# A scatter stage in which ScalarE, not VectorE, normalises the tokens

**Profile.** How to read it: one execution, slowest core, us unless ns; L and a number is a source line. 1 busy time by engine, 2 the same in 40 slices (tenths; PEclk the granted TensorE clock), 3 DMA queues, 4 the chain that set the end, 5 groups by cost and what they waited for, 6 DMA issues and landing times. The chain is left out here.

```text
span 1152.2 us, 12242 instructions
## 1 busy us (share of the span) xinstructions
PE 1012.4 (88%) x3980; PEld 511.5 (44%) x3980; DVE 780.5 (68%) x1208; ACT 572.0 (50%) x1023; POOL 40.3 (3%) x54
## 2 busy tenths in 40 slices
PE   1887889999589878759999999899999999979997
PEld 1333334444356657633444443344444434445564
DVE  4333444443689653889989899998876599856632
ACT  3444343221589531355555555546656656636564
POOL 0000000000010020100000000000000020010100
PEclk9999999999899887869999999999999999999999
DMA  8999999995352486400000000000000989247885
GB/s 284 419 421 420 418 417 421 420 380 196 95 175 109 146 304 217 170 19 1 1 1 1 1 1 0 1 1 1 0 1 0 320 168 215 59 165 292 295 307 184
DMA packets 80286, 202.85 MB, mean 176 GB/s; under 512 B 7077, under 2 KB 25413, under 8 KB 72038
## 3 DMA queue, kind: packets, MB, share of 16 engines
q1 hardware_dynamic: 73926, 186.28, 43.1%
q0 software_dynamic: 6304, 15.86, 6.1%
HBM read 141.30 MB, written 18.87 MB: 139 GB/s over the span
## 5 line engine op out<-in xcount | busy, mean ns | idle before, releaser
L1705 PE MATMUL late_psum<-att_z,keep_x 128*128 128x512 f32 x1024 | 455.3, 600 | 16.8 <-DVE att_z L1527 11.6
L1513 ACT ACTIVATE att_z<-rows_r_rows,attn_token 128x2048 f32<-128x2048 f32 x127 | 265.8, 2095 | 201.1 <-PE late_psum L1705 201.1
L1527 DVE SCALAR_TENSOR_TENSOR att_z<-att_z,attn_token,masked_mask 128x2048 f32<-128x2048 f32 x127 | 297.1, 2345 | 43.5 <-ACT att_z L1513 42.1
L1705 PEld LDWEIGHTS late_psum<-att_z,keep_x 128*128 128x128 f32 x1024 | 191.9, 191 | 262.6 <-issue 233.0
L426 PE MATMUL gcn_acc<-gcnp_cols,gcnp_y 128*128 128x512 f32 x512 | 229.4, 605 | 43.8 <-DMA gcnp_cols<-in_adjT 23.9
L426 PEld LDWEIGHTS gcn_acc<-gcnp_cols,gcnp_y 128*128 128x128 f32 x512 | 97.2, 193 | 175.4 <-issue 171.3
L344 ACT ACTIVATE gcnp_rows<-gcnp_rows 128x1344 f32<-128x1344 f32 (+7 forms) x56 | 75.8, 1353 | 148.8 <-DMA gcnp_rows<-in_adj 148.4
L388 DVE TENSOR_SCALAR masked_mask<-gcnp_cols 128x2048 uint8<-128x2048 f32 x64 | 77.1, 1222 | 20.3 <-DMA gcnp_cols<-in_adjT 20.3
L1536 DVE TENSOR_SCALAR att_lower<-att_z,attn_token 128x2048 uint8<-128x2048 f32 x64 | 82.2, 1286 | 6.5
L1914 ACT ACTIVATE mlp_hT<-late_psum,mlp_bias 128x64 f32<-128x64 f32 x256 | 56.3, 329 | 36.9 <-PE late_psum L2050 36.5
L1962 DVE COPY mlp_rows<-late_psum 128x256 f32<-128x256 f32 x64 | 26.8, 423 | 53.2 <-PE late_psum L2041 52.9
(11 more groups left out here) (306 smaller groups left out, 844.4 us busy)
## 6 DMA issues: line engine op xcount, KB each, us to landing
gcnp_cols<-in_adjT SPq DMA_DIRECT2D x64, 1024.0 KB, 10.5
mlp_picked<-masked_mask SPq DMA_DIRECT2D x64, 512.0 KB, 3.3
masked_mask<-in_L_ffn_WrT SPq DMA_DIRECT2D x2, 4096.0 KB, 19.7
masked_mask<-masked_mask POOLq DMA_DIRECT2D x2, 4096.0 KB, 39.0
gcnp_rows<-in_adj SPq DMA_DIRECT2D x12, 672.0 KB, 8.6
gcnp_rows<-in_adj SPq DMA_DIRECT2D x8, 928.0 KB, 10.2
gcnp_rows<-in_adj SPq DMA_DIRECT2D x8, 800.0 KB, 11.6
scat_swT<-swT_scratch SPq DMA_DIRECT2D x12, 512.0 KB, 5.0
```

Source lines behind the costliest of these rows:

```text
L1513: nc.scalar.activation(z[:, n % RING, :], core.r_rows[:, half * HALF:(half + 1) * HALF], ACT.Relu, scale=core.token[:, j, LOW:LOW + 1], bi ...
L1527: nc.vector.scalar_tensor_tensor(out=zn, in0=zn, scalar=core.token[:, j, HIGH:HIGH + 1], in1=core.mask[:, j, half * HALF:(half + 1) * HALF ...
L1705: last = nc.tensor.matmul(core.psum[:, ACC_BANKS[p][half][k], :], core.x[:, j, :], z[:, n % RING, k * BANK:(k + 1) * BANK], start=j == 0, ...
```

**Timings so far.**

| what | value |
|---|---|
| median of 3 runs | 1157.63 us (1155.49 to 1158.66) |
| the profiled execution | 1153.96 us, of which its span 1152.2 us |
| busy over the span | PE 88%, DVE 68%, ACT 50%, POOL 3% |
| the stage of the change | 445.7 to about 510 us of the span |

**Computes.**

```python
x = x + _L0_ffn_ref(_layernorm(x, axis=-1)[None], ...)[0]
x = x + _L1_gnn_ref(_layernorm(x, axis=-1), L1_gnn_h0, L1_gnn_a, L1_gnn_temp, adj, 1)

def _layernorm(x, axis=-1, eps=1e-05):
    m = jnp.mean(x, axis=axis, keepdims=True)
    v = jnp.var(x, axis=axis, keepdims=True)
    return (x - m) / jnp.sqrt(v + eps)

# in _L0_ffn_ref, its last step
out = jnp.einsum('bhgc,bhng->bhnc', ot, sw).transpose(0, 2, 1, 3).reshape(B, N, D_INNER)
return out @ out_w.T + out_b
# in _L1_gnn_ref, its first
feat_1 = x @ a[:Fdim]
feat_2 = x @ a[Fdim:]
e = jax.nn.leaky_relu(feat_1 + feat_2.T, ALPHA)
```

**Patch.** ScalarE normalises. VectorE makes two columns per tile, the reciprocal of the root and a shift, -mean * rstd (function `invert`), and ScalarE does each tile with one activation, Identity(scale * x + shift), in place, after its wait for `saved`. `invert(k - 1)` stands ahead of `add(k)` in VectorE's order, where reciprocal and normalising stood behind it; on ScalarE `normalise(k - 1)` stands ahead of `roots(k)`. One semaphore, `by_vector`, counts the columns and the products of each group in turn.

```diff
+    shift = st.sb("shift", [P, NT])
...
-    feats_ready = st.sem("feats_ready")
+    by_vector = st.sem("by_vector")
...
         @block.scalar
...
+            def normalise(g):
+                act.wait_ge(by_vector, 2 * g + 1)
+                act.wait_ge(saved[g % 2], 16 * (g // 2 + 1))
+                for t in range(4 * g, 4 * g + 4):
+                    ins = nc.scalar.activation(core.x[:, t, :], core.x[:, t, :], ACT.Identity, scale=rstd[:, t:t + 1], bias=shift[:, t:t + 1])
+                ins.then_inc(normed, 1)
+
             def diagonals(g):
-                act.wait_ge(feats_ready, g + 1)
+                act.wait_ge(by_vector, 2 * g + 2)
...
             for k in range(NB + 1):
+                if k >= 1:
+                    normalise(k - 1)
                 if k < NB:
                     roots(k)
...
         @block.vector
...
-            def normalise(g):
+            def invert(g):
                 tiles = slice(4 * g, 4 * g + 4)
                 dve.wait_ge(rooted, g + 1)
                 own(nc.vector.reciprocal(rstd[:, tiles], root[:, tiles]))
-                dve.wait_ge(saved[g % 2], 16 * (g // 2 + 1))
-                dve.wait_ge(counted, g + 1)
-                for t in range(4 * g, 4 * g + 4):
-                    ins = nc.vector.tensor_scalar(core.x[:, t, :], core.x[:, t, :], mv[:, t, 0:1], rstd[:, t:t + 1],
-                                                  ALU.subtract, ALU.mult)
-                ins.then_inc(normed, 1)
+                nc.vector.scalar_tensor_tensor(out=shift[:, tiles], in0=mv[:, tiles, 0], scalar=-1.0, in1=rstd[:, tiles],
+                                               op0=ALU.mult, op1=ALU.mult).then_inc(by_vector, 1)
...
-                nc.vector.tensor_reduce(feats[:, :, tiles], prod[:, :, :, :], AX.X, ALU.add).then_inc(feats_ready, 1)
+                nc.vector.tensor_reduce(feats[:, :, tiles], prod[:, :, :, :], AX.X, ALU.add).then_inc(by_vector, 1)
...
             for k in range(NB + 1):
+                if k >= 1:
+                    invert(k - 1)
                 if k < NB:
                     add(k)
                 if k >= 1:
-                    normalise(k - 1)
                     products(k - 1)
 
-            dve.wait_ge(feats_ready, NB)
+            dve.wait_ge(by_vector, 2 * NB)
```

**Predicted.** TensorE's diagonals, rows and scatter bound the stage, 13.55 us per pair; afterwards ScalarE's 5.92 us per group would. The last reduce ending at 501.97, not 505.09, gains 3.1 us: 1157.63 - 3.1 = 1154.5 us, range 1150.5 to 1159.0.

**Effect.** Change in run time: -0.34%.

The changed kernel took 1155.38 us in the median of 20 runs, the kernel before 1158.45 in the median of 20: a ratio of 0.9966, 95% interval 0.9954 to 0.9979. On 1158.45 us that is a gain of 3.9 us (2.4 to 5.3); the medians lie 3.07 apart. The forecast was 1154.5 us and a gain of 3.1. One execution of the kernel before took 1769.72 us and is left out of the ratio.

The account below looks back on a forecast made before the run.

Parts of the forecast that it names:

- TensorE's way round: Scatter stage before: waiting on diagonals, rows and scatter on TensorE sets the pace, 13.55 us per pair of groups.
- The price of ScalarE's work: Normalising on ScalarE: 481 ns per 128x128 ACTIVATE, 1.64 us for a group's four with overlap, against 1.12 on VectorE.
- The cheap price: Rival: a bias column on ScalarE's ACTIVATEs is as good as free, four take 1.28 us; 1151 to 1152 us, chance 0.15.
- The ring: Scatter stage after: ScalarE's diagonals, copy and normalising, then VectorE's products and reduce, set the pace, 5.92 us per group.
- The saving DMA: The wait for `saved` moves to ScalarE: first store lands at 455.90, starting normalise(0); later stores, longest 5.0 us, just hidden.
- The slow scatter: TensorE idles 3.1 us before rows(0) and scatter(3), so scatter(3) runs at the lower clock, 5.26 us.
- second rival: No change seen: some executions before lack slow odd scatters, or attention gives gain back; 1155 to 1158 us, chance 0.22.
- The sum: Last reduce of the stage ends at 501.97 instead of 505.09, a gain of 3.1 us; median 1154.5 us.
- The table rival: Identity not in Sqrt's table: ScalarE loads one before every normalise, 1.28 us in each group's turn; 1163.9 us, chance 0.08.
- The rival of the work in full on the path: Reciprocal, normalise and products in series without overlap: each group gains 0.74 us, 5.9 in all; 1163.5 us, chance 0.04.
- the same: Outcome for the whole kernel: no difference from before that a measurement can tell, about 0.3% or 3.5 us; chance 0.55.
- faster: Outcome for the whole kernel: a gain beyond the measurable 0.3%, 3.5 us; chance 0.32.

Follow-up runs that it names:

- experiment 1: Kernel before, with TensorE's rows one turn later, rows(k - 3) where rows(k - 2) stood: 1153.11 us, ratio 0.9950, stage 52.89 us.
- experiment 7: Changed kernel with two more ACTIVATEs (Copy into a spare tile) ahead of each group's normalising on ScalarE: 1155.94 us, ratio 0.9988 to the kernel before.
- experiment 3: Changed kernel with ScalarE's copy_rows(k - 3) behind normalise(k - 1) instead of ahead: 1153.65 us, ratio 0.9958 to the kernel before.
- experiment 2: Changed kernel with TensorE's rows one turn later: 1153.35 us, ratio 0.9957 to the kernel before, stage 55.31 us.
- experiment 4: Changed kernel with TensorE's rows one turn later and copy_rows behind the normalising on ScalarE: 1152.51 us, ratio 0.9948 to the kernel before.
- experiment 5: Kernel before with the reciprocal ahead of the next addition, normalising still on VectorE: 1157.36 us, ratio 0.9992, stage 57.18 us.
- experiment 6: Changed kernel with invert behind add(k), ScalarE still normalising: 1161.42 us, ratio 1.0036 to the kernel before, stage 65.37 us.

**Why the prediction was right.**

*What bounded the kernel before.* TensorE's way round, as said: without it the stage falls by 6.5 us and VectorE's 5.71 us per group come through (experiment 1). The slow clock is the larger part of that way's cost, 4.6 us of the 6.5.

*The price of ScalarE's work.* 481 ns per ACTIVATE was worked out from lines 1510 and 1513, and 481 was measured (32 instructions, 478 to 492); four take 1.64 us, as reckoned. The cheap price, a rival with a chance of 0.15, is out. The Trainium skill's ScalarE: Activation LUTs, in What ACT_TABLE_LOAD costs, has 186 ns plus 0.833 ns per element for constant scale and bias, 93 ns more for each column operand, and an overlap of 93 ns between neighbours; by that an estimate for this instruction is 479 ns, and the trace agrees with its 481. The scalar_tensor_tensor of `invert` was priced at 0.22 us from a 128x1 and took 0.16.

*The ring.* 5.92 us per group was forecast, 5.91 measured, and VectorE's wait in it 1.1 against 1.15. That this ring sets the pace, and not something of the same length, is shown from both sides: 0.58 us more on ScalarE make the turn 0.58 longer (experiment 7), 0.48 less make it 0.48 shorter (experiment 3), and what freed the kernel before hardly moves this one (experiment 2).

*The saving DMA.* It held ScalarE once, in front of normalise(0), as forecast. "Just hidden" was right for this kernel and no more than that: in experiments 3 and 4, with shorter turns, a store was late by 1.19 and 0.59 us. And it was luck in part: the longest store took 6.3 us and not 5.0, and landed 0.14 us ahead of its normalising.

*The slow scatter.* TensorE idled 3.08 us ahead of rows(0) and scatter(3), and scatter(3) took 5.36, for 3.1 and 5.26 forecast (by the forecast's own times, 461.53 - 458.32, the idling is 3.2); the later ones took 3.73. That scatter(3) was slow is luck: after 3.02 us in experiment 3 and 3.37 in experiment 7 the same scatter took 3.73. So the step from two idle stretches that were followed by a slow scatter to a third that will be does not hold.

*What the gain is made of.* By these profiles it is nearly all clock. The new ring leaves TensorE 1.2 us of idling per group in place of 2.78 per pair, and after these shorter stretches every scatter took 3.73 us. Had scatter(3), (5) and (7) run at the higher clock before, that stage would have taken an estimated 59.36 - 4.6 = 54.8 us, and the changed kernel without its slow scatter some 55.3 (experiment 2): the change would then gain nothing. The prediction has this as its second rival. Of the odd scatters with the old order on TensorE, the profiles show three of three slow before and two of three in experiment 5; in how many of the timed executions they are slow no run shows.

*The sum.* 3.1 us forecast in the stage, 3.3 measured. Most of the difference stands in products(0): their reduce ended 14.32 us behind the first scatter, where the forecast had 460.16 - 445.73 = 14.43, and scatter(3) followed it. The median forecast stood on three executions, 1157.63 - 3.1; on the median of 20 it would have been 1155.35, beside 1155.38 measured.

*The table rival.* No load stands between the roots and the normalising; Identity costs none beside Sqrt, as Copy did. The rival of the work in full on the path is what experiment 6 shows, at +6.0 us of stage against the 5.9 forecast for it, and only where invert stands behind the addition. That the two numbers agree is chance, as TensorE's way set the pace there, 14.2 to 15.6 us per pair, and the rival added 0.74 us to each group.

*What missed.* The chances: "the same" had 0.55 and "faster" 0.32, with the line between them at 0.3%, 3.5 us. The ratio puts the gain at 0.34%, just on the side of "faster", the medians at 3.07 us on the other, and 0.3% lies inside the interval: the runs don't decide between the two. The forecast for the profiled execution itself, 1150.9, missed: it took 1153.34, since TensorE ran at the lower clock at the head of its MLP stage; the prediction had looked for such a loss at the head of the attention. And one sum is off: the cheap price without a slow scatter(3) gives 498.2 for the last reduce, not 498.4, which changes neither its time nor its chance.

**What to carry to other kernels.**

Where several engines with programs in order wait for each other in a ring, follow one group round it and add up the turns; busy shares (51% for ScalarE) don't show that an engine has no room. Before moving work to another engine, see whether a consumer stands too early in some engine's order: here one matrix product behind the next scatter instead of ahead of it gave 6.5 us of stage, the move 3.3. Ask also what a wait costs beyond itself: most of both gains is that the odd scatters, which came after an idle stretch, no longer ran at the lower clock. And a move of work pays only with the order that lets it overlap: the engine alone lost 6.0 us of stage, VectorE's order alone gained about 0.5, the two together 3.3.

**What the runs showed of the hardware that was not expected.**

The idle time ahead of a burst does not by itself tell which clock it gets: after 2.63 us one scatter took 5.36 us and the next 3.73 (experiment 5), and after 3.08 us scatter(3) took 5.36 in the changed kernel, but 3.73 after 3.02 us in experiment 3 and after 3.37 us in experiment 7. One such scatter is 1.6 us, so a chance of that size lies in the length of such a stage in a single profile.
